# Key stage in another group order and skewed by one; substitution in parts of four columns, masks on ScalarE, stores on GpSimd

**Trace summary.** The page is one execution under the profiler, slowest core; times in us unless marked ns, Lnnn a source line. Parts: engine busy times, 40 slices in busy tenths (PEclk is TensorE's granted clock), DMA queues, the critical chain, the costliest instruction groups (busy, mean ns, idle before and its releaser), DMA issues. The chain is left out here.

```text
span 2824.5 us, 51090 instructions
## 1 busy us (share of the span) xinstructions
PE 2464.3 (87%) x17672; PEld 1155.9 (41%) x17672; DVE 2026.3 (72%) x3781; ACT 1441.3 (51%) x1821; POOL 336.9 (12%) x668
## 2 busy tenths in 40 slices
PE   4605578889999989999999999999999999996787
PEld 3504466656666632332333323323323233324676
DVE  6478323356556578998998989989989899943554
ACT  3501133443333315666666666666666666673433
POOL 2410024441222241000000000000000000002000
PEclk8755788889999978999999999999999999997999
DMA  4413654410211222010101010101010101000000
GB/s 125 110 48 73 149 164 134 131 31 0 75 38 57 67 90 64 16 31 17 31 16 32 16 32 16 31 17 31 16 32 16 32 16 31 16 5 6 23 15 23
DMA packets 127735, 132.59 MB, mean 47 GB/s; under 512 B 27632, under 2 KB 103792, under 8 KB 127344
## 3 DMA queue, kind: packets, MB, share of 16 engines
q1 hardware_dynamic: 127472, 129.17, 17.1%
HBM read 74.17 MB, written 46.14 MB: 43 GB/s over the span
## 5 line engine op out<-in xcount | busy, mean ns | idle before, releaser
L1568 ACT ACTIVATE e_Pt<-e_psS 128x1024 f32<-128x1024 f32 x1024 | 992.8, 1021 | 494.6 <-PE e_psS L1602 491.3
L1472 DVE TENSOR_REDUCE e_mx<-e_psM 128x1 f32<-128x512 f32 x1024 | 659.1, 687 | 59.4 <-PE e_psM L1593 55.9
L1472 DVE TENSOR_REDUCE mx<-e_psM 128x1 f32<-128x512 f32 x984 | 633.3, 687 | 78.0 <-PE e_psM L1593 74.7
L1613 PE MATMUL e_psO<-e_Pt,e_Vh 128*32 128x512 f32 x4096 | 549.0, 608 | 0.7 <-ACT e_Pt L1568 0.7
L1593 PE MATMUL e_psM<-e_XS,e_QS 96*128 96x512 bf16 x1536 | 532.9, 387 | 5.8 <-DVE e_mx L1472 5.1
L1602 PE MATMUL e_psS<-e_QS,e_XS 128*128 128x512 bf16 x1536 | 458.6, 381 | 16.8 <-issue 14.5
L1593 PEld LDWEIGHTS e_psM<-e_XS,e_QS 96*128 96x128 bf16 x1536 | 148.4, 97 | 478.9 <-DVE e_mx L1472 227.1
L1602 PEld LDWEIGHTS e_psS<-e_QS,e_XS 128*128 128x128 bf16 x1536 | 147.5, 98 | 170.8 <-ACT e_Pt L1568 23.8
L1543 POOL TENSOR_TENSOR e_M<-e_mneg,e_one 128x16 bf16<-128x16 f32 x32 | 7.1, 221 | 1387.9 <-DVE e_mneg L1477 1387.8
L1613 PEld LDWEIGHTS e_psO<-e_Pt,e_Vh 128*32 128x32 f32 x4096 | 80.8, 108 | 215.8 <-issue 214.2
L1593 PE MATMUL e_psM<-XS,QS 96*128 96x512 bf16 x472 | 166.7, 393 | 2.0 <-PEq L943 2.0
(11 more groups left out here) (250 smaller groups left out, 2662.3 us busy)
## 6 DMA issues: line engine op xcount, KB each, us to landing
e_QS<-qp SPq DMA_DIRECT2D x144, 64.0 KB, 2.5
e_XS<-xp SPq DMA_DIRECT2D x144, 64.0 KB, 2.6
kv<-a_vs SPq DMA_DIRECT2D x8, 1024.0 KB, 5.6
d_kn<-kv SPq DMA_DIRECT2D x32, 256.0 KB, 3.0
d_kg<-kv SPq DMA_DIRECT2D x64, 128.0 KB, 2.8
d_tbd<-tn SPq DMA_DIRECT2D x128, 64.0 KB, 2.2
vx<-m_vst SPq DMA_DIRECT2D x8, 1024.0 KB, 6.3
e_Vh<-vx SPq DMA_DIRECT2D x32, 256.0 KB, 2.6
```

The source lines that it names most:

```text
L1472: v.reduce_max(mx[r % 2][:, t, q:q + 1], psM[place(t * NQC + q) % MB][:], AX.X).then_inc(max_used, 1)
L1568: a.activation(Pt[kt % 2][:, half * 2 * QC:(half + 1) * 2 * QC], psS[half][:].rearrange("p a c -> p (a c)"), ACT.Exp, scale=float(d) ** -0 ...
L1613: last = t_.matmul(psO[32 * j:32 * j + 32], Vh[r % 2][:, kt], Pt[kt % 2][:, j * QC:(j + 1) * QC], start=(kt == 0), stop=(kt == KT - 1))
```

**Starting point.**

| what | value |
|---|---|
| median of 3 runs | 2828.24 us (2821.4 to 2830.61) |
| the profiled execution, its own time | 2826.24 us |
| its span in the trace | 2824.5 us |
| mean granted TensorE clock | 0.921 |
| key stage, first work of the substitution stage | 0 to 146 us, 154.8 us |
| substitution stage up to the next stage's first work | to 332.0 us |
| busy over the span: TensorE, VectorE, ScalarE, GpSimd | 2464.3, 2026.3, 1441.3, 336.9 us |

**Task.**

```python
def step(S, inp):
    k_t, v_t, q_t = inp
    S = lam * S
    u = beta * (v_t - jnp.einsum('kv,k->v', S, k_t))
    S = S + k_t[:, None] * u[None, :]
    o = jnp.einsum('kv,k->v', S, q_t)
    return (S, o)
```

**Modification.** The key stage takes the groups in the order 0, 1, 4, 5, 2, 3, 6, 7 (`at`), which is the first half of both sequences and then the second; TensorE turns group g+1 ahead of the value products of group g, and the engines' programs are shifted to match. The block `na` and the semaphores of its transfers into N outlive the stage, and the last of them are waited for in the substitution stage, ahead of its second half. In the substitution stage a row t > 6 is worked in parts of four columns, each only from its own first column on; before, every part ran from column 0. The masks of the first half's joined blocks go from VectorE to ScalarE (eight pieces a block), VectorE no longer interleaves them, the joined blocks are stored through GpSimd's queue, the diagonal blocks' stores come behind all loads of their half, and ScalarE issues half of one load.

```diff
--- before.py
+++ after.py
@@ -75,6 +75,9 @@
     lam_c, mask, decay, push = T["lam_c"], T["mask"], T["decay"], T["push"]
+    na, n_stored = T["na"], T["n_stored"]
+    HG = NG // (2 * B)
+    at = [(s % (NG // 2) // HG) * (NG // B) + (s // (NG // 2)) * HG + s % HG for s in range(NG)]
...
@@ -108,27 +110,30 @@
             sp.dma_start(s_in[:, 0:1], W["lam_logit"].to_broadcast([P, 1])).then_inc(scal_loaded, 16)
             sp.dma_start(s_in[:, 1:2], W["eta"].to_broadcast([P, 1])).then_inc(scal_loaded, 16)
             sp.dma_start(ident[:], T["ident_in"]).then_inc(w_loaded, 16)
+            def load_x(g):
+                tiles = slice(GT * at[g], GT * (at[g] + 1))
+                sp.dma_start(X[:, tiles], xt[:, tiles]).then_inc(x_loaded[g % 2], 16)
+
             for g in range(2):
-                sp.dma_start(X[:, GT * g:GT * (g + 1)], xt[:, GT * g:GT * (g + 1)]).then_inc(x_loaded[g], 16)
+                load_x(g)
             sp.dma_start(wT[:], W["wT"].rearrange("(k p) n -> p k n", p=P)).then_inc(w_loaded, 16)
             sp.dma_start(bet[:], W["beta"].to_broadcast([P, D])).then_inc(b_loaded, 16)
             for g in range(2, NG):
                 sp.wait_ge(x_loaded[g % 2], g // 2 * 16)
-                sp.dma_start(X[:, GT * g:GT * (g + 1)], xt[:, GT * g:GT * (g + 1)]).then_inc(x_loaded[g % 2], 16)
+                load_x(g)
...
                     sp.dma_start(N[64 * b + x:64 * b + x + P // C, hf].rearrange("x t h s -> x t (h s)"),
                                  na[:, g % 2, KC * j:KC * j + KC].rearrange("p k r o s -> p (k r o s)")).then_inc(n_stored[g % 2], 16)
             for par in range(2):
                 sp.wait_ge(v_stored[par], NG // 2 * 16)
-                sp.wait_ge(n_stored[par], NG // 2 * 16 * GT)
 
         @block.vector
         def _(dve):
...
@@ -209,12 +214,18 @@
             constants()
             moments(1)
             dve.wait_ge(powers, 1)
+            keep_turned(0)
+            norms(0)
+            moments(2)
             for g in range(NG):
-                keep_turned(g)
-                norms(g)
-                if g + 2 < NG:
-                    moments(g + 2)
-                keep_products(g)
+                if g >= 1:
+                    keep_products(g - 1)
+                if g + 1 < NG:
+                    keep_turned(g + 1)
+                    norms(g + 1)
+                if g + 3 < NG:
+                    moments(g + 3)
+            keep_products(NG - 1)
 
         @block.gpsimd
         def _(pool):
...
@@ -275,35 +286,44 @@
...
             act.wait_ge(scal_loaded, 32)
             a.activation(s_t[:, 0:1], s_in[:, 0:1], ACT.Exp, scale=-1.0).then_inc(expz, 1)
             keys(0)
             square(0)
+            keys(1)
+            square(1)
             for g in range(NG):
                 mask(g)
-                if g + 1 < NG:
-                    keys(g + 1)
+                if g >= 1:
+                    earlier(g - 1)
                 values(g)
-                if g + 1 < NG:
-                    square(g + 1)
-                earlier(g)
+                if g + 2 < NG:
+                    keys(g + 2)
+                    square(g + 2)
+            earlier(NG - 1)
 
         @block.tensor
         def _(pe):
             t_ = nc.tensor
             pe.wait_ge(w_loaded, 32)
-            for g in range(NG):
-                par = g % 2
+
+            def turn(g):
                 pe.wait_ge(tanh_done, (g + 1) * GT)
                 if g >= 1:
                     pe.wait_ge(turned_kept, g)
                 for k in range(KC):
                     for j in range(GT):
-                        last = t_.transpose(psT[:, k, j * P:(j + 1) * P], xa[:, par, j, k * P:(k + 1) * P], ident[:])
+                        last = t_.transpose(psT[:, k, j * P:(j + 1) * P], xa[:, g % 2, j, k * P:(k + 1) * P], ident[:])
                 last.then_inc(turned, 1)
+
+            turn(0)
+            for g in range(NG):
+                par = g % 2
+                if g + 1 < NG:
+                    turn(g + 1)
                 pe.wait_ge(turned_kept, g + 1)
                 if g >= 1:
                     pe.wait_ge(v_kept, g)
@@ -329,11 +349,15 @@
 
     nbeta, ksq, mask, nO, ident, N = T["nbeta"], T["ksq"], T["mask"], T["nO"], T["ident"], T["N"]
     NM = NT // 4
+    n_stored = T["n_stored"]
+    W4 = 4
+    firsts = [range(0, t, W4) if t > 6 else [0] for t in range(C)]
+    room = max(sum((min(s + W4, t) - s) * (t - s) for s in firsts[t]) if t > 6 else t * t for t in range(C)) * H
     with ExitStack() as c:
         sb = lambda n, s, dt=F32: c.enter_context(nc.sbuf_tensor("t_" + n, s, dt))
         ps = lambda n, s: c.enter_context(nc.psum_tensor("t_" + n, s, F32))
         sem = lambda n: c.enter_context(nc.semaphore("t_" + n))
-        own = sb("own", [P, (C - 1) * H * (C - 1)]); Tm = sb("Tm", [P, 2, C, H, C])
+        own = sb("own", [P, room]); Tm = sb("Tm", [P, 2, C, H, C])
         later = [sb(f"later{i}", [P, 4, D]) for i in range(2)]; Tf = [sb(f"Tf{i}", [P, 2, 2, P]) for i in range(2)]
         A = [sb(f"A{i}", [P, 4, 4, P]) for i in range(2)]; low = [sb(f"low{i}", [P, 4, D]) for i in range(2)]
         psA = ps("psA", [P, 4, 512]); psB = [ps(f"psB{i}", [P, 2, D]) for i in range(2)]; psT = [ps(f"psT{i}", [P, 2, 2, P]) for i in range(2)]
@@ -350,44 +374,30 @@
 
         by_half = tn.rearrange("(x f t) (g n) -> f g x t n", f=2, t=C, g=2)
 
+        def load_part(eng, m, c0, c1):
+            hf, s = m // 4, m % 2
+            for cc in range(c0, c1):
+                x = 32 * (m % 4) + 8 * cc
+                eng.dma_start(later[s][:, cc], Tm[x:x + 8, hf].rearrange("x t h i -> x t (h i)")).then_inc(l_loaded[s], 16)
+
         @block.sync
         def _(sp):
-            def solved(hf):
+            def load_group(m):
+                if m >= 2:
+                    sp.wait_ge(a_done, 8 * (m - 1))
+                load_part(sp, m, 0, 2 if m == 4 else 4)
+
+            sp.wait_ge(pchain, 3)
+            sp.dma_start(by_half[1, 0], Tm[:, 1].rearrange("p t h i -> p t (h i)")).then_inc(z_stored, 16)
+            for hf in range(2):
                 sp.wait_ge(t_ready, hf + 1)
-                load_group(4 * hf)
-                load_group(4 * hf + 1)
+                for k in range(4):
+                    load_group(4 * hf + k)
                 for b in range(B):
                     x0 = (b * L + hf * HALF) // WT
                     for f in range(2):
                         sp.dma_start(by_half[f, f, x0:x0 + HALF // WT],
                                      Tm[64 * b + f:64 * b + 64:2, hf].rearrange("p t h i -> p t (h i)")).then_inc(d_stored, 16)
-
-            def load_group(m):
-                hf, s = m // 4, m % 2
-                if m >= 2:
-                    sp.wait_ge(a_done, 8 * (m - 1))
-                for cc in range(4):
-                    x = 32 * (m % 4) + 8 * cc
-                    sp.dma_start(later[s][:, cc], Tm[x:x + 8, hf].rearrange("x t h i -> x t (h i)")).then_inc(l_loaded[s], 16)
-
-            def store_low(m):
-                sp.wait_ge(b_kept, 2 * (m + 1))
-                r0 = tile_of(m, 0) * P
-                dst = tn[r0:r0 + 4 * P].rearrange("(c r t) (g n) -> r g t c n", c=4, r=4, g=2)
-                for r in range(4):
-                    sp.dma_start(dst[r, 1, 0:C], low[m % 2][32 * r:32 * r + C]).then_inc(low_stored[m % 2], 16)
-
-            sp.wait_ge(pchain, 3)
-            sp.dma_start(by_half[1, 0], Tm[:, 1].rearrange("p t h i -> p t (h i)")).then_inc(z_stored, 16)
-            for hf in range(2):
-                solved(hf)
-                for k in range(4):
-                    m = 4 * hf + k
-                    if k + 2 < 4:
-                        load_group(m + 2)
-                    store_low(m)
-            for s in range(2):
-                sp.wait_ge(low_stored[s], NM // 2 * 64)
             sp.wait_ge(d_stored, 16 * 8)
 
         @block.gpsimd
@@ -405,6 +415,14 @@
                 for t in range(C):
                     last = g_.memset(Tm[:, hf, t, :, t:t + 1], 1.0)
                 last.then_inc(zeroed, 1)
+            for m in range(NM):
+                pool.wait_ge(b_kept, 2 * (m + 1))
+                r0 = tile_of(m, 0) * P
+                dst = tn[r0:r0 + 4 * P].rearrange("(c r t) (g n) -> r g t c n", c=4, r=4, g=2)
+                for r in range(4):
+                    g_.dma_start(dst[r, 1, 0:C], low[m % 2][32 * r:32 * r + C]).then_inc(low_stored[m % 2], 16)
+            for s in range(2):
+                pool.wait_ge(low_stored[s], NM // 2 * 64)
 
         @block.vector
         def _(dve):
@@ -413,9 +431,17 @@
 
             def substitute(hf, t):
 
-                o = own[:, 0:t * H * t].rearrange("p (j h k) -> p j h k", j=t, h=H)
-                ch.link(v.tensor_tensor(o, N[:, hf, t, :, 0:t].unsqueeze(1).to_broadcast([P, t, H, t]), Tm[:, hf, 0:t, :, 0:t], ALU.mult))
-                ins = v.tensor_reduce(Tm[:, hf, 0:t, :, t], o, AX.X, ALU.add, negate=True)
```

(53 more changed lines are left out.)

**After the run.** The kernel now needs 2.2% less time.

The changed kernel takes 2761.63 us (median of 4 runs, 2758.13 to 2769.51), beside 2826.91 us for the kernel before (4 runs, 2821.4 to 2830.61). The ratio is 0.9779, with a 95% interval of 0.9761 to 0.9797. The profiled execution took 2758.78 us, its span is 2757.0 us, the mean granted clock 0.942 (0.921 before).

The account below looks back on a forecast made before the run. The first 332 us run in series, so gains there should arrive nearly whole. Terms of -12, -5, -10 and -24 us sum to -51, less 3 for slower clock or DMA contention: 2780 us, range 2763 to 2798.

Parts of the forecast that it names:

- filling TensorE's wait: Key stage: the skew puts the next group's transposes into TensorE's idle time before the value products; about -12 us.
- the late wait: Boundary to the substitution stage: the last blocks' landing in N is no longer waited for there; about -5 us.
- 3 us off the gain for a slower clock or busier transfers: Whole kernel: 3 us taken off the summed gain of 51 us for slower clock or DMA contention.
- First half's rows: Substitution stage: fewer product elements per half, less 38 more instructions, release the first loads earlier; -10 us.
- Joining: From release of the first loads to the next stage: ScalarE sets the pace, 103 us where before 127; -24 us.
- SyncE's late arrival at the second half's loads: Substitution stage: SyncE reached these loads only at 276.83 before and is now free of the stores; no size given.
- slow stores by GpSimd: Substitution stage: stores over 10 us each make buffers wait, stage ends some 60 us later, 2840 us; slower: 0.03.

**Why the prediction was right in direction and mechanism, and its sizes were not.**

The forecast was 2780 us, 2763 to 2798; the measured 2761.63 us lies 1.4 us under the range. The gain was 65 us for a forecast of 48. The kernel before was itself 1.3 us faster in this comparison than the 2828.24 us from which the forecast started. The main cause of the outcome is that three serial stretches at the kernel's start became shorter, with nothing behind them to take the time back: the key stage by 22 us, the first half's solution by 10.5 us, joining with the second solution by 26 us, together 58.6 of the 67.5 us between the two profiled spans. With the key stage alone changed, the next stage began 19.6 us earlier and the kernel was 18.6 us faster, which shows that such time arrives whole.

**Key stage, forecast -12 us for filling TensorE's wait and -5 us for the late wait: right, but the first size by luck.** The transposes of the next group, turned one group ahead (the skew), fill the wait ahead of the value products, as said: 29.0 us of idle time, of which 13.6 us is the start, became 0.6, and with the skew alone taken out it was 28.9 again. Not waiting for the last blocks at the boundary was worth 7.3 us (11.1 to 3.8 us of idle time) for 5. The stage gained 22.1 us in the changed kernel; over all six kernels that have the new key stage, with the same instructions in it, it ended at 131.7 to 137.4 us, 17.4 to 23.1 us earlier than before, and 9.5 to 15.2 us earlier than with the skew taken out. The forecast's 12 us lies inside that.

Its working left out two things that work against each other. The first is the clock. TensorE's granted clock in this stretch went from 0.75 to 0.87 (a mean over its two levels, 1.2 and 2.4 GHz), and its busy time for the same 2,232 instructions from 78.8 to 68.3 us; without the skew it was 78.1 us at 0.76. The durations of one value product (nanoseconds, least, median, most), before:

```profile
L312 PE MATMUL a_psV<-a_wT,a_xaT x128: 379/631/797, 28.5 to 136.3; 128*128 128x256 f32 x128
```

and after:

```profile
L332 PE MATMUL a_psV<-a_wT,a_xaT x128: 376/379/635, 31.1 to 119.0; 128*128 128x256 f32 x128
```

Before, most of the products ran at the slow level, right behind their wait; after, most run at the fast one, right behind the transposes. The Trainium skill, "TensorE: Matmul & The Clock Gate", Part 1, says that the engine's clock is halved by default and released by activity; the two medians agree with that. The second is new gaps: inside the products of keys with keys, TensorE's idle time, which the profile puts down to nothing but issue, grew from 17.5 to 26.9 us, and no run tells its cause. So the skew saved 15 us of waits within the loop and 10 us of busy time, less 9 us of new gaps and a start some 3 us later, 13 of the 14.2 us by which the stage was longer without it. How much of that is the clock's is not settled: across the six kernels TensorE's busy time was 68.3 to 74.3 us and the gaps 20.9 to 26.9 us, and the kernel with whole rows, at 72.0 us and a clock of 0.82, ended the stage 1.0 us before the changed one with its 68.3 us. The forecast had taken 3 us off the gain for a slower clock or busier transfers; the clock, at least, went the other way.

**First half's rows, -10 us: right.** The first half was solved in 39.5 us for 50.0. With only the rows worked whole again it took 10.4 us more, and they cost nothing further down (101.4 us for 101.2), as the forecast said of the second half.

**Joining, -24 us: right by two errors that cancel.** The forecast had 103 us from the release of the first loads to the next stage's first work; measured were 101.2 us. But the first half, 62 us in the forecast, took 49.3 (172.2 to 221.4): a mask on ScalarE is 3.0 us and not 4, since overlapped pieces start every 0.36 us and the estimate took nearly 0.5 us for each, and what follows it in a turn took 1.4 us and not 2.3, as the products behind the mask took 1.17 us in the later turns for 2.09 in the first two. A turn was 4.4 us and not 6.3. The rest, 41 us in the forecast, took 52: the second half's loads took 10.2 us from the last block kept to the first transpose (221.4 to 231.6), not 6, and of the 41.8 us behind them, for which the forecast had 35, the turns took 34.6 and the last stores with the barrier 7.2. Half of the first of those loads stands in ScalarE's own program behind the first half's last block and is issued last, at 220.8 us; no run moved it alone, so what it costs or saves is open.

**What in it was worth what.** The 26 us of joining are 20.9 in the first half, 1.0 between the halves and 7.2 in the second half, less 3.3 at the end. The 20.9 us are VectorE's: with the first half's masks back on VectorE that part took 60.6 us for 49.3, and with whole rows as well 70.2, as in the kernel before. So the masks are worth 11 us by themselves, and the shorter rows of the second half another 9 to 10 us that show only while VectorE sets the pace; with the masks on ScalarE they are hidden. The rest is the order of loads and stores: with SyncE storing the joined blocks in turn with the loads again, joining took 109.8 us for 101.2. The forecast named SyncE's late arrival at the second half's loads and gave it no term of its own. That arrival is worth only 1.5 us, because in the changed kernel the second half's first transpose still starts 10.2 us behind the last block kept (11.2 before, 11.7 with SyncE's stores back). The larger part lies inside the halves, 3.4 us in the first and 6.9 in the second, where TensorE waits for loads that stand behind stores (3.63 us and 5.28 us for one load each).

**The feared way to a loss, slow stores by GpSimd, did not occur.** The stores' own issue times, by SyncE before and by GpSimd after (nanoseconds, least, median, most):

```profile
L378 SPq DMA_DIRECT2D tn<-t_low x32: 302/427/1997, 232.4 to 329.4; - x32
L423 POOL DMA_DIRECT2D tn<-t_low x32: 512/512/721, 198.4 to 268.0; - x32
```

Four stores took 2.0 us to issue on GpSimd, and on SyncE between 1.7 us, where they stood alone, and 4.9 us, right behind loads. They land later, a median of 4.2 us for 2.2 behind the issue, which counts only once, at the stage's end: from the last block kept to the next stage's first work it took 7.2 us for 3.9. The Trainium skill, "DMA: Bandwidth & Descriptors", "Rules for kernel authors", says that spreading transfers over the issuing engines does not help bandwidth and saves only the sequencer's issue time. The traces agree in so far as nothing here landed sooner: what was saved is SyncE's time for issuing stores and the time in which loads stood behind a store that was not yet ready.

**Behind the changed stages: open.** The profiled execution gained 8.9 us behind the next stage's first work, where nothing was changed. Across the eight profiled kernels, with the same instructions there, this rest took 2481.7 to 2494.4 us, and 2492.1 with the key stage alone changed for 2492.5 before. So 8.9 us lies inside what executions differ by, and no run ties it to the change. With the key stage alone, with whole rows and with both whole rows and masks on VectorE, the gain in medians over the kernel before agrees within 1 us with the gain at the next stage's first work; for the changed kernel the medians give 65.3 us (the ratio 62.5) and that mark 58.6. Each single edit to the changed kernel (whole rows, masks back, stores back, no skew) cost 12 to 22 us on the medians, which were timed beside other runs of the kernel before, and only 9.6 to 15.5 us at that mark.

**What to carry to other kernels.**

Where stages are divided by barriers, take the marks between them from each trace and compare edits by those: here the joining's parts came back to about 1 us, while the key stage's own mark varied by 5.7 us with the same instructions and medians taken on different occasions were off by several. Split a stage further at its own events before a wait is given a price: SyncE's late arrival stood in front of an 11.9 us wait of TensorE, and in the changed kernel, where it is gone, that wait is still 10.8 us. When a wait of TensorE is filled with its own work, price the clock too: the matmuls behind the wait may be the ones that ran at half speed. Then look at what the faster engine waits for next. And estimate a row of small instructions by the distance of their starts, not by the duration of one.

**What the runs showed of the hardware.**

- The key stage, the same instructions in six kernels, ended anywhere from 131.7 to 137.4 us, with TensorE's busy time from 68 to 74 us at granted clocks of 0.81 to 0.87. The end did not follow the busy time: the earliest had 72.0 us, the latest 71.6.
- Eight ScalarE pieces of 128x256 from PSUM took 3.02 us together at 490 ns each, so one starts every 0.36 us. VectorE does the same 128x2048 product in 2.29 us.
- A store of 64 KB issued by GpSimd occupied its queue 0.51 us, hardly varying; one issued by SyncE had a median of 0.43 us and took from 0.30 to 2.0. From issue to landing the median was 4.2 us by GpSimd and 2.2 by SyncE.
- Rows of the substitution in up to four instructions cost as forecast: a product of 3600 elements, 3.91 us, became four of 960 or fewer, 2256 in all, 2.71 us together.
